# Mixture stage of a perceiver kernel: one token buffer per chunk, tokens requested ahead of the weights, TensorE's chunk loop written out

## What was changed

The residual buffer grows from two to eight tiles. The norm reads tiles 0 and 1 of a chunk from `xb_in` and tiles 2 to 7 from `xb_res`, and the residual sum reads all eight from `xb_res`; tiles 0 and 1 are loaded into both, the others once. Tiles 2 to 7 come in two loads of three tiles, 0 and 1 in one more. For chunk 0 all token loads are issued first, and then the eight weights and the biases; for a later chunk, the first two tiles are asked for at the start of the chunk before, tiles 2 to 4 after its fifth result, and the others after its last. TensorE's loop over the chunks becomes a Python loop that writes the code out four times; the other compute engines keep their loops, and the queue of SyncE has one loop of three turns.

```diff
-        xb_res = Bm("xb_res", [2, D])
+        xb_res = Bm("xb_res", [CR, D])
...
-            def load_xb(c, i):
-
-                sp.dma_start(xb_in[:, i % 2, :], x_after_a[bass.ds(c * (CR * P) + i * P, P), :]).then_inc(xb_loaded[i % 2].sem, 16)
+            def load_first_two(c):
+                for i in range(2):
+                    sp.dma_start(xb_in[:, i, :], x_after_a[bass.ds(c * (CR * P) + i * P, P), :]).then_inc(xb_loaded[i].sem, 16)
+
+            def load_part(c, lo, hi, event):
+                rows = x_after_a[bass.ds(c * (CR * P) + lo * P, (hi - lo) * P), :]
+                sp.dma_start(xb_res[:, lo:hi, :], rows.rearrange("(i p) d -> p i d", p=P)).then_inc(event.sem, 16)
+
+            def load_early_part(c):
+                load_part(c, 2, 5, xb_again[0])
+
+            def load_late_parts(c):
+                load_part(c, 5, CR, xb_again[1])
+                load_part(c, 0, 2, xb_again[1])
...
+            def chunk_b(c, ahead):
                 if ahead:
-                    for i in range(2):
-                        sp.wait_ge(xnb_ready.sem, xnb_ready.at(c, CR - 1 + i))
-                        load_xb(c + 1, i)
+                    sp.wait_ge(xnb_ready.sem, xnb_ready.at(c, 2))
+                    load_first_two(c + 1)
                 for i in range(CR):
...
-                    sp.dma_start(xb_res[:, i % 2, :], x_after_a[rows, :]).then_inc(xb_again[i % 2].sem, 16)
...
+                    sp.wait_ge(xb_out_ready.sem, xb_out_ready.at(c, i + 1))
+                    sp.dma_start(x_after_b[bass.ds(c * (CR * P) + i * P, P), :], xb_out[:, i % 2, :]).then_inc(xb_stored[i % 2].sem, 16)
+                    if ahead and i == 4:
+                        load_early_part(c + 1)
+                if ahead:
+                    load_late_parts(c + 1)
+
+            load_first_two(0)
+            load_early_part(0)
+            load_late_parts(0)
+            for n in range(8):
+                load_weight(n)
+            load_biases()
+            with sp.Fori(0, CHUNKS - 1) as c:
+                chunk_b(c, True)
+            chunk_b(CHUNKS - 1, False)
...
             pe.wait_ge(b_small_loaded, 48)
-            with pe.Fori(0, CHUNKS) as c:
+            for c in range(CHUNKS):
                 chunk_b(c)
...
+                def tokens(i):
+                    return xb_in[:, i, :] if i < 2 else xb_res[:, i, :]
+
                 def spread(c, i):
-                    loaded = xb_loaded[i % 2]
-                    dve.wait_ge(loaded.sem, loaded.at(c, 16 * (i // 2 + 1)))
-                    then(dve.bn_stats(b_stats[:, :], xb_in[:, i % 2, :]))
+                    if i < 2:
+                        dve.wait_ge(xb_loaded[i].sem, xb_loaded[i].at(c, 16))
+                    elif i in (2, 5):
+                        part = xb_again[i // 5]
+                        dve.wait_ge(part.sem, part.at(c, part.per))
+                    then(dve.bn_stats(b_stats[:, :], tokens(i)))
...
                 def result(i):
-                    again, stored = xb_again[i % 2], xb_stored[i % 2]
-                    dve.wait_ge(again.sem, again.at(c, 16 * (i // 2 + 1)))
+                    stored = xb_stored[i % 2]
                     dve.wait_ge(stored.sem, stored.at(c, 16 * (i // 2)))
                     dve.wait_ge(moe_made.sem, moe_made.at(c, i + 1))
-                    dve.tensor_tensor(xb_out[:, i % 2, :], banks[:, 2 + i % 2, 0:D], xb_res[:, i % 2, :], ALU.add)\
+                    dve.tensor_tensor(xb_out[:, i % 2, :], banks[:, 2 + i % 2, 0:D], xb_res[:, i, :], ALU.add)\
                        .then_inc(xb_out_ready.sem, 1)
```

More of the change, by code:

```diff
@@ L451, in perceiver_kernel @@
         b_small_loaded = sem("b_small_loaded")
-        xb_loaded = [dma_event(sem(f"xb_loaded_{n}"), 16 * CR // 2) for n in range(2)]
-        xb_again = [dma_event(sem(f"xb_again_{n}"), 16 * CR // 2) for n in range(2)]
+        xb_loaded = [dma_event(sem(f"xb_loaded_{n}"), 16) for n in range(2)]
+        xb_again = [dma_event(sem(f"xb_again_{n}"), 16 * (n + 1)) for n in range(2)]
         xb_stored = [dma_event(sem(f"xb_stored_{n}"), 16 * CR // 2) for n in range(2)]
@@ L767, in _ @@
-            chunk_b(CHUNKS - 1, False, False)
+                    sp.wait_ge(xb_out_ready.sem, xb_out_ready.at(c, i + 1))
[7 more added lines that the diff above has]
+            load_late_parts(0)
@@ L2204, in normal @@
                     dve.wait_ge(b_rstd_ready.sem, b_rstd_ready.at(c, i + 1))
-                    dve.tensor_scalar(xnb[:, i, :], xb_in[:, i % 2, :], b_mean_var[:, 0:1], b_rstd[:, :],
+                    dve.tensor_scalar(xnb[:, i, :], tokens(i), b_mean_var[:, 0:1], b_rstd[:, :],
                                       ALU.subtract, ALU.mult).then_inc(xnb_ready.sem, 1)
```

## The program it belongs to

```python
def _L0_ffn_ref(x, controller, f1, f2, bias):
    ne = controller.shape[1]                                   # 16
    d = x.shape[-1]                                            # 256
    grouped = x.reshape(x.shape[:-2] + (-1, ne, d))
    logits = jnp.einsum('...btd,des->...btes', grouped, controller)   # 16 x 4 experts
    logits = logits + tie
    perm = (logits == jnp.max(logits, axis=-3, keepdims=True)).astype(x.dtype)
    sel = jnp.einsum('...btd,...btes->...besd', grouped, perm)
    inner = jax.nn.relu(jnp.einsum('...besd,desf->...besf', sel, f1) + bias)
    inter = jnp.einsum('...besf,esfd->...besd', inner, f2)
    out = jnp.einsum('...besd,...btes->...btd', inter, perm)
    return out.reshape(x.shape)

x = x + cross_attention(layernorm(x), ctx)       # stage A, with the next line
x = x + self_attention(layernorm(x))
x = x + _L0_ffn_ref(_layernorm(x, axis=-1), ...) # the mixture stage
x = x + cross_attention_2(layernorm(x), ctx)     # last stage, with the two next lines
x = x + self_attention_2(layernorm(x))
x = x + linear(layernorm(x))
```

## The kernel as it stood

| | us | what it is |
|---|---|---|
| time | 3867.8 | median of 3 runs, 3860.83 to 3875.61 |
| profiled execution | 3862.88 | its own time |
| its span | 3861.0 | first to last event of the trace |
| TensorE, matmuls | 3450.8 | busy, 89% of the span |
| TensorE, weight loads | 2313.7 | busy, 60%, beside the matmuls |
| VectorE | 2297.9 | busy, 60% |
| ScalarE | 1714.4 | busy, 44% |
| GpSimd | 218.5 | busy, 6% |
| mean granted TensorE clock | 0.953 | share of full speed |
| loads of tokens for the norm | 2.1 | median of 32 loads of 128 KB, issue to landing |
| loads of tokens for the residual | 2.3 | median of 32 loads of 128 KB, issue to landing |
| loads of expert weights | 8.8 | median of 8 loads of 1 MB, issue to landing |

### Profiler output for the unedited kernel

How to read it: one execution, slowest core, us unless ns; L and a number is a source line. 1 busy time by engine, 2 the same in 40 slices (tenths; PEclk the granted TensorE clock), 3 DMA queues, 4 the chain that set the end, 5 groups by cost and what they waited for, 6 DMA issues and landing times.

```text
span 3861.0 us, 98648 instructions
## 1 busy us (share of the span) xinstructions
PE 3450.8 (89%) x37314; PEld 2313.7 (60%) x37314; DVE 2297.9 (60%) x6821; ACT 1714.4 (44%) x4677; POOL 218.5 (6%) x360
## 2 busy tenths in 40 slices
PE   8999999999999999999986777888888888888884
PEld 4665666566666666566654565666666666666663
DVE  2434343434334343434444553888999999989997
ACT  3434343433434343434432334555555555555552
POOL 0000000000000000000000000010000001100000
PEclk9999999999999999999997898999999999999996
DMA  2211000000000000000005111000000000000000
GB/s 79 52 23 25 18 11 18 11 19 10 19 11 18 17 11 18 11 19 10 19 5 129 46 37 49 19 19 22 19 24 19 19 19 20 22 19 19 24 7 8
DMA packets 118877, 92.99 MB, mean 24 GB/s; under 512 B 36176, under 2 KB 117504, under 8 KB 118272
## 3 DMA queue, kind: packets, MB, share of 16 engines
q1 hardware_dynamic: 118784, 91.65, 8.7%
HBM read 70.62 MB, written 12.60 MB: 22 GB/s over the span
## 4 chain that ended last, share of the span: by engine, by line
issue 85%; PE 5%; POOL 4%; DVE 3%; DMA 1%; ACT 1%; POOLq 0%; SPq 0%; DVEq 0%; ACTq 0%
PE banks L1201 1%; PE banks L1276 1%; PE banks L1220 1%; POOL rstd L834 1%; POOL z_barred L876 1%; POOL match_w L868 1%; DMA xb_in<-x_after_a 1%; POOL match_w L866 0%; PE banks L1154 0%; POOL rstd L857 0%; ACT selT L1739 0%; PE banks L1174 0%; POOL rstd L861 0%; PE banks L1268 0%; DMA xb_res<-x_after_a 0%
## 5 line engine op out<-in xcount | busy, mean ns | idle before, releaser
L934 PE MATMUL banks<-cT,wkv 128*128 128x512 f32 x1024 | 509.3, 621 | 5.2 <-ACT kT L1607 0.9
L934 PE MATMUL banks<-wkv,cT 128*128 128x512 f32 x1024 | 480.4, 602 | 16.4 <-ACT v L1607 15.0
L1633 ACT ACTIVATE probs<-banks,neg_max 128x256 f32<-128x256 f32 x512 | 237.4, 470 | 404.1 <-DVE neg_max L2020 404.1
L2027 DVE COPY probsT<-banks 128x512 f32<-128x512 f32 x256 | 177.0, 692 | 295.3 <-PE banks L994 295.3
L1607 ACT ACTIVATE v<-banks 128x512 f32<-128x512 f32 x256 | 152.9, 597 | 447.0 <-PE banks L934 447.0
L1809 ACT ACTIVATE probs<-probs,neg_max 128x256 f32<-128x256 f32 x512 | 253.4, 497 | 161.4 <-DVE neg_max L2333 158.7
L934 PEld LDWEIGHTS banks<-cT,wkv 128*128 128x128 f32 x1024 | 175.1, 190 | 220.8 <-issue 199.1
L934 PEld LDWEIGHTS banks<-wkv,cT 128*128 128x128 f32 x1024 | 181.8, 190 | 186.0 <-issue 156.1
L1268 PE MATMUL banks<-ident,probs 128*128 128x128 f32 x1024 | 176.8, 313 | 95.4 <-ACT probs2T L1780 81.5
L2020 DVE TENSOR_REDUCE neg_max<-banks 128x2 f32<-128x512 f32 x256 | 174.0, 690 | 107.9 <-PE banks L982 107.8
L1268 PEld LDWEIGHTS banks<-ident,probs 128*128 128x128 f32 x1024 | 130.4, 158 | 151.5 <-ACT probs2T L1780 99.9
(11 more groups left out here) (306 smaller groups left out, 6513.9 us busy)
## 6 DMA issues: line engine op xcount, KB each, us to landing
c_in<-in_ctx SPq DMA_DIRECT2D x32, 512.0 KB, 4.0
cc_in<-in_ctx SPq DMA_DIRECT2D x32, 512.0 KB, 3.9
f<-in_L_ffn_f SPq DMA_DIRECT2D x8, 1024.0 KB, 8.8
x_in<-in_x SPq DMA_DIRECT2D x32, 128.0 KB, 2.0
v<-v SPq DMA_DIRECT2D x64, 64.0 KB, 2.0
x_after_a<-x_out SPq DMA_DIRECT2D x32, 128.0 KB, 1.7
xb_in<-x_after_a SPq DMA_DIRECT2D x32, 128.0 KB, 2.1
xb_res<-x_after_a SPq DMA_DIRECT2D x32, 128.0 KB, 2.3
```

The costliest lines, as they stand in the source:

```text
L934: last = pe.matmul(bank[:, cols], lhs(h), rhs(h), start=h == 0, stop=h == DH - 1)
L1633: last = act.activation(probs[:, i % 2, hh, :], s_ps[:, i % 2, hh, :], ACT.Exp, bias=neg_max[:, n:n + 1], accum_out=row_sum[:, n:n + 1])
L2027: dve.tensor_copy(probsT[:, i % 2].rearrange("p a b c -> p (a b c)"), pT_ps)\
```

## Forecast, written ahead of the run

The mixture stage was taken as bound by TensorE, except for chunk 0's memory waits and the hand-overs between chunks. Terms 6 + 10 + 3 + 3 = 22 us off 3867.8 gave 3846 us, range 3836 to 3859.

## On the chip

About level: a run takes 0.44% less time than it did.

The changed kernel took 3848.17 us (median of 9 runs, 3843.3 to 3854.36) against 3863.75 us for the kernel before, run beside it: ratio 0.9956, 95% interval [0.9946, 0.9965], 15.6 us less. The profiled execution took 3844.8 us.

What follows compares the result with a forecast made beforehand.

Steps and rivals of the forecast that it cites:

- The hand-over, 10 us forecast: Between chunks, TensorE's 3.45 us loop turn and VectorE's 2.92 us residual wait run side by side; removing both three times gives 10 us.
- the rival that I named: At the hand-over, the 3.45 us are fetching of instructions and stay in straight code; part of the case ending near 3872 us.
- Chunk 0, 6 us forecast: At the stage's start, tokens first give back only about 6 of 22.8 us of waits, since weights saturate the DMA engines.
- The end of the stage, 3 us forecast: In chunk 3, the last sum no longer waits for its residual load: 3 us.
- The residual waits inside the result parts, 3 us forecast: In each result stage, smaller residual waits give about 0.7 us a chunk, together 3 us.
- Nothing is added to TensorE's path.: In the mixture stage, the same arithmetic is done and TensorE's path gets no added time; no term against the change.
- the strongest way to the other side: Mixture stage: the 3.45 us stay in straight code, chunk 0 gains nothing, written-out code adds fetch pauses; near 3872 us.

## Review

### Why the prediction was right, and where its steps missed

**The outcome.** I forecast 22 us less, 3846 us in a range of 3836 to 3859; it became 3848.2, 15.6 us less than the kernel before (span 18.0 us less in the profiled executions). That the time came within 2 us is in part luck: the kernel before took 3863.75 us beside the changed one and not the 3867.8 that I counted from, which hides 4 of the 6 us by which the gain fell short. I also gave the better chance, 0.56, to a gain of over 0.5%; it was 0.44%.

The main cause is the turn of TensorE's loop over the chunks. With the loop put back and all else of the change kept, 2.2 of the 15.6 us were left (ratio 0.9995, interval 0.9986 to 1.0004). A second cause is the residual loads, and hardly before the loop is gone: writing out the loop alone gave 5.7 us, and with the residual's buffer eight tiles deep beside it 13.9 us. The order of chunk 0's requests is a third, smaller part. The mixture stage by its parts, in one profiled execution of each kernel, and the time of each against the kernel before beside it:

| us | chunk 0 up to its products | three hand-overs | expert products | result parts | sum | time, less than before |
|---|---|---|---|---|---|---|
| kernel before | 51.1 | 94.56 | 91.4 | 56.0 | 293.1 | |
| changed kernel | 47.0 | 82.72 | 94.2 | 52.2 | 276.1 | 15.6 |
| changed, loop put back | 46.7 | 95.21 | 92.6 | 54.9 | 289.3 | 2.2 |
| before, loop written out | 53.0 | 84.74 | 96.9 | 57.0 | 291.6 | 5.7 |
| before, loop written out, residual buffer eight deep | 53.0 | 80.17 | 95.6 | 52.2 | 281.0 | 13.9 |
| changed, chunk 0's tokens between its weights | 50.6 | 81.47 | 95.8 | 55.6 | 283.4 | 12.0 |

A hand-over counts here from a chunk's last matmul to the next chunk's first expert product.

**The hand-over, 10 us forecast.** The forecast said that TensorE's pause of 3.45 us without any wait is its loop's turn, that VectorE's wait of 2.92 us for the residual runs beside it, and that the change removes both. The turn was right, and so was its size: the three pauses were 10.30 us and are gone, and the hand-overs took 11.8 us less in all. The two waits were not equal partners, though. The turn held nearly everything: written out alone, it took 9.8 us off the hand-overs, though TensorE then stood for 2.80 us before the third tile, held by the late residual. The buffers and the new order without it took nothing off (95.21 us against 94.56): VectorE was ready and waited 4.01 us for TensorE. Behind the written-out loop the deeper residual buffer was worth 4.6 us more (80.17 against 84.74).

By the trace, the pause is a load of code that TensorE has to wait for. In each of the six turns seen, three in the kernel before and three with the loop put back, the DMA queue for instructions starts a packet of 16 KB 0.4 to 0.8 us behind the chunk's last matmul, and TensorE goes on 1.4 to 1.7 us behind its end. The changed kernel starts none between 2107.3 and 2119.1 us, around its first hand-over; at the two others one starts 0.6 and 1.8 us behind the last matmul, and TensorE runs on. So the rival that I named, that the pause is fetching of instructions, had the cause right, and was wrong in that it would stay in straight code.

The step left out what comes with the pause: behind it the first two transposes take 0.69 us at a granted clock of 0.50, which is 1.2 GHz, instead of 0.44 at 1.00, and the mean clock of the whole routing is 0.74 instead of 0.81 to 0.86. The Trainium skill, page "TensorE: Matmul & The Clock Gate", Part 1, says that an idle TensorE falls to 1.2 GHz and a busy one is released to 2.4; the trace agrees, with 0.50 behind the pause and 1.00 without it.

**Chunk 0, 6 us forecast.** The forecast said that VectorE's waits for tokens behind the weights, 22.8 us, would give back only about 6, since the weights must be loaded in either order. Counted from the last store of the stage before, the first expert product came at 47.0 us instead of 51.1: 4.1 us. The step's reason, that loads as a whole and not the tokens set the floor, holds, and putting the late tokens between the weights again moved the start to 50.6. What the step named as the last load was wrong. The last weight landed at 2072.0 us of the span, and TensorE waited on until 2076.3 for the biases, which are asked for behind the weights. Their form, single numbers of 4 bytes, isn't what sets the start: read as whole rows they left it at 47.4 us. Why they land so late stays open.

**The end of the stage, 3 us forecast.** The forecast was that the last chunk's last sum would no longer wait for its residual, for which it took the 2.92 us of the sum before the first hand-over. This term was mis-sized: the gap to the next stage's first matmul went from 7.47 to 6.60 us, 0.9 us. That chunk also requests the next one's tokens between its residual loads. The last chunk doesn't, and its last sum began only 1.1 us behind TensorE's last matmul, and now 0.1.

**The residual waits inside the result parts, 3 us forecast.** The result parts became 3.8 us shorter in all. VectorE's waits there, for the residual before, fell from 14.7 us to 7.0; its sums now wait for stores that free the two-deep output buffer. Half of the 3.8 isn't the buffer's: TensorE's busy time in these parts fell by 1.9 us, from 13.20 to 12.73 in a part at full clock, and it did so only in straight code; with the deep buffer and the loop kept, a part still had 13.20 busy and took 13.59 us in three of four chunks, against 12.99 in the last three of the changed kernel.

**"Nothing is added to TensorE's path."** The forecast's sum had no term against the change, and this step failed. The expert products take 94.2 us instead of 91.4. The second set of products, in chunks 1 to 3, took 42.2 us before and 39.6 with the loop put back, but 43.6 to 44.5 in all five kernels with the chunks written out. It has pauses without any wait, the later ones 126 or 127 matmuls apart:

```profile
2151.60 2.30 PE L1211 MATMUL banks<-xnb,f 64*64 64x64 f32 x126 [0.82 <-issue]
2155.50 2.27 PE L1211 MATMUL banks<-xnb,f 64*64 64x64 f32 x127 [1.60 <-issue]
2159.33 1.50 PE L1211 MATMUL banks<-xnb,f 64*64 64x64 f32 x85 [1.55 <-issue]
```

These rows are the changed kernel's in chunk 1; over the four chunks the pauses of this line are 14.9 us in 12 before, 12.9 us in 12 with the loop put back, and 16.0 us in 14 after. They are loads of code too: in all three kernels TensorE goes on 1.2 to 1.5 us behind the end of a 16 KB instruction packet, at every one of them. So code is loaded in the loop as well as in straight code (41 such packets before and 37 after, between 2075 and 2325 us), and the straight code has two pauses more in this line. The other part of the 2.8 us is the first set of products, 37.6 us instead of 36.4, at a granted clock that came back later in one chunk (0.71 against 0.78 to 0.85 in the kernel before). That part isn't the straight code's by what these runs show: with the loop put back the set took 39.5 us.

I had named further fetch pauses in written-out code in the strongest way to the other side; the products as a whole cost 2.8 us against the kernel before, instead of undoing the gain. So the sum ran 4.1 + 10.5 + 1.3 + 3.8 - 2.8 = 16.9 us in the stage, and 0.9 behind it; the 1.3 is the routing of chunks 1 to 3.

**How far the parts are known.** The medians carry intervals of some 4 to 5 us to either side, the kernel before had a median of 3863.8 us beside four of the six kernels and of 3868.3 beside the other two, and single profiled executions wander by as much: in the kernel with chunk 0's tokens between the weights, a result part took 14.87 us at a clock of 0.86, where the same code took 13.00 a chunk later. That the loop's turn is the larger part is well outside of this. That the residual loads count beside the written-out loop (5.7 against 13.9 us) is just outside: the intervals of the two ratios, 0.9980 to 0.9998 and 0.9951 to 0.9977, do not meet, but of the 4.8 us by which the result parts differ between these two, 3.3 went with a clock of 0.87 and 0.88 in two of them. That the order is worth 3.6 us by the medians is inside; against the kernel with the loop written out and the deep residual buffer it would be 1.7. The profiled starts show it better: the first expert product comes 46.7 to 47.4 us behind the last store with the tokens first, in three kernels, and 50.6 to 53.0 us with tokens between the weights, in four.

### What to carry to other kernels

Where two engines' waits end together, one of them may be worth nearly all and the other nothing until the first is gone: here 9.8 us of 11.8 for the loop's turn, and nothing for the buffers alone. Look in the timeline for what ends within a microsecond of the wait you want to remove, try each change by itself, and compare the stretch in the traces beside the total time, which can come out as forecast for other reasons. A pause that ends on "issue" at the first instruction of a loop's body is the loop's turn, and a packet on the instruction queue inside it says that code is loaded; with few turns, each of them long, writing the loop out is a change of one line, and it also shortens the low clock behind the pause. It isn't free: count the pauses inside the straight code against it. When tokens and weights share a queue that is busy throughout, a new order moves only the slack between the last token and the last weight, not the waits that the profile lists.

### What the runs showed of the hardware

- A turn of TensorE's loop over the chunks, with 1216 matmuls in its body, costs 3.35 to 3.94 us of idle time in the six turns seen, and a 16 KB packet of the instruction queue lies in each; straight code has no gap there, though such packets come in it too. The Trainium skill, page "Runtime: NRT & Kernel Launch", section "Instruction fetch mechanics", says that a taken branch out of the fetched pages must wait for the target page; the trace agrees with 3.45 us here. TensorE's loop over the rounds of the first stage, in the same kernel, shows no such pause and no packet of this queue between 112 and 1926 us: its turns load no code.
- The same section of the Trainium skill, page "Runtime: NRT & Kernel Launch", calls the crossing of a 16 KiB block of instructions mostly hidden. In the second set of products it is not: 126 to 127 matmuls with their weight loads lie between pauses of up to 1.8 us, and each pause ends 1.2 to 1.5 us behind the end of a 16 KB instruction packet. They are there with the loop and without, and the measurement decides.
- The same transposes and products of a result part at a clock of 1.00 kept TensorE busy for 13.20 us in looped code and 12.73 in straight code. This was not expected, and no run explains it.
- SyncE stood for 5.3 to 8.3 us at each of the last three requests for weights, when five of them and the tokens had been requested in a row. In the kernel before, where the same eight requests come 1 to 6 us apart, each took 0.4 to 0.7 us.
